# Mixing the channels of the first batch's first 24 pairs ahead of the node product, through DRAM

## What was changed

For the first 24 pairs of the first batch the channel product is taken before the node product. In the beginning each chunk of 16 nodes is loaded once, summed over time by VectorE, multiplied by the folded channel matrix on TensorE (six fp32 matmuls, the chunk as the stationary operand), copied back into its buffer by ACT and stored to DRAM; the first 24 pairs then load their transposed operand from there. In these pairs TensorE adds the bias with one further matmul per time step, VectorE scales straight out of PSUM, and POOL adds a plainly loaded `x`. `y_hi`, `y_lo`, the channel mix and the accumulating load are gone there. The second batch's sums over chunks move from TensorE's `fold_time` to POOL. The units of the second batch's making and search are other ones.

```diff
+FIRST = 24
+GROUPS = CN * 2 * FIRST // P
...
-MAKE_1 = [5, 8, 22, 26]
-SEARCH_1 = [20, 20, 38, 38]
-SPREAD_1 = [18, 18, 20, 20]
-MASK_1 = [38, 39, 59, 60]
+MAKE_1 = [2, 5, 20, 26]
+SEARCH_1 = [16, 16, 38, 38]
+SPREAD_1 = [22, 22, 20, 20]
+MASK_1 = [39, 40, 60, 61]
 PROJECT_H, PROJECT_WH = 45, 47
-PROJECT_WH_0 = 50
+PROJECT_H_1, PROJECT_WH_0 = 48, 50
+
+MIXED_EARLY = 11
...
+def mixing_at(b, u):
+    if b == -2:
+        return {53: [11], 54: [12]}.get(u, [])
+    early = {13: 0, 14: 2, 15: 11, 16: 13, 17: 15}
+    return [j for j in range(13, CHUNKS) if b == -1 and u == early.get(j, 17 + 2 * (j - 18))]
+
+
+def taking_at(b, u):
+    if b == -2:
+        return {47: [10], 56: [11], 59: [12]}.get(u, [])
+    return [j for j in range(13, CHUNKS) if b == -1 and u == (2 * (j - 13) if j < 18 else 13 + 2 * (j - 18))]
+
+
+def adding_at(b, u):
+    if b == -2:
+        return {45: [0, 1], 50: [2], 53: [3], 57: [4]}.get(u, [])
+    return [k for k in range(5, CHUNKS) if b == -1 and u == 2 * (k - 5)]
 

...
+        mixed = nc.dram_tensor("mixed_dram", (N, 2 * FIRST, C), F32).ap()
...
+        homes = [rest[:, 0:2, :], prob[:, 2:4, :], rest[:, 2:4, :]]
+        homes += [early[:, k, :, :] for k in (0, 1, 4, 5, 2, 3, 6, 7)]
+        homes += [early[:, k, :, :] for k in range(8, EARLY)]
+        homes += [o_sb[:, k, :, :] for k in range(OB)]
+        homes += [x_nat[:, k, :, :] for k in range(XN)]
+        homes += [xt_in[:, k, :, :, :].rearrange("p i s c -> p (i s c)").rearrange("p (s n) -> p s n", s=2) for k in range(XT)]
+        HOMES_A, HOMES_B = 3, 4
+        assert len(homes) == CHUNKS
+
+        def home(j):
+            return homes[j].rearrange("p s n -> p (s n)")
+
+        def mix_banks(j):
+            return ps_y[0] if j % 2 == 0 else ps_out
+
+        def first_banks(g):
+            return (ps_y[0], ps_y[1], ps_out)[g % 3]
+
+
+        added = bias_e
+
...
+            mixed_xt = mixed.rearrange("(i p) (q k) c -> q p i (k c)", p=P, k=2)
+            mixed_chunks = mixed.rearrange("(j n) (u g) c -> j (n u) (g c)", n=CN, g=GROUPS)
+
+            def load_first(j):
+                sp.dma_start(home(j), x_time[0, :, j * CN:(j + 1) * CN, :].rearrange("c n t -> c (n t)")).then_inc(first_in[j], 16)
+
+            def store_first(j):
+                sp.wait_ge(first_taken, j + 1)
+                landed = first_out_a if j < HOMES_A else first_out_b if j < HOMES_A + HOMES_B else first_out_c
+                sp.dma_start(mixed_chunks[j], home(j)[:, :GROUPS * P]).then_inc(landed, 16)
 
...
             def load_xt(g):
                 if g < STEPS:
                     if g >= XT:
                         sp.wait_ge(xl_ready, 2 * (g - XT + 1))
-                    sp.dma_start(xt_in[:, g % XT, :, :, :], xt_flat[g]).then_inc(xt_landed[g % XT], 16)
+                    if g < FIRST:
+                        sp.dma_start(xt_in[:, g % XT, :, :, :].rearrange("p i k c -> p i (k c)"), mixed_xt[g]).then_inc(xt_landed[g % XT], 16)
+                    else:
+                        sp.dma_start(xt_in[:, g % XT, :, :, :], xt_flat[g]).then_inc(xt_landed[g % XT], 16)
+
+            def load_x(g):
+                if g < FIRST:
+                    if g >= XN:
+                        sp.wait_ge(row_done, 2 * (g - XN + 1))
+                    sp.dma_start(x_nat[:, g % XN, :, :], x_flat[g]).then_inc(x_landed[g % XN], 16)
 
...
+            for j in range(STAGE, CHUNKS):
+                load_first(j)
+            sp.dma_start(emb_sb[:, :], emb).then_inc(tables_in, 16)
+            for dst, src in ((cw_sb, cw), (cwa_sb, cwa)):
+                sp.dma_start(dst[:, :, :], src.rearrange("(i p) m -> p i m", p=P)).then_inc(tables_in, 16)
+            for k in range(STAGE):
+                load_chunk(CHUNKS + k)
+            for j in range(CHUNKS):
+                store_first(j)
+                if j >= MIXED_EARLY:
+                    load_chunk(CHUNKS + STAGE + j - MIXED_EARLY)
+            for k in range(CHUNKS - MIXED_EARLY, CHUNKS - STAGE):
+                load_chunk(CHUNKS + STAGE + k)
+            sp.wait_ge(first_out_a, 16 * HOMES_A)
+            sp.wait_ge(first_out_b, 16 * HOMES_B)
+            sp.wait_ge(first_out_c, 16 * (CHUNKS - HOMES_A - HOMES_B))
+            for g in range(XT):
+                load_xt(g)
+            for g in range(XN):
+                load_x(g)
+            for k in range(STAGE):
+                load_chunk(2 * CHUNKS + k)
...
+                if 0 <= g - 2 < FIRST:
+                    store(g - 2)
+                    load_x(g - 2 + XN)
+                if g - 3 >= FIRST:
                     store(g - 3)
...
+            def mix_first(j):
+                pe.wait_ge(first_in[j], 16)
+                if j >= 2:
+                    pe.wait_ge(first_taken, j - 1)
+                columns = home(j).rearrange("p (n g) -> p g n", g=T * CN // P)
+                for k in range(GROUPS):
+                    last = nc.tensor.matmul(mix_banks(j)[:, k // 4, (k % 4) * P:(k % 4 + 1) * P], columns[:, k, :], pT[:, :], start=True, stop=True)
+                last.then_inc(first_mixed, 1)
 
             def project_h(r):
-                pe.wait_ge(summed, sums_done(r))
-                pe.wait_ge(relu_done, r * NT)
-                nc.tensor.matmul(ps_adj[:, 0, :], wT_sb[:, :], xs[:, :], start=True, stop=True).then_inc(h_ps, 1)
-
-            def fold_time(j):
-                c = CHUNKS + j
-                pe.wait_ge(staged[c % STAGE], 16 * (c // STAGE + 1))
-                for k in range(2):
-                    last = nc.tensor.matmul(ps_out[:, 0, :], wT_sb[:, :], stage_slots(c)[:, k, :], start=j == 0 and k == 0, stop=j == CHUNKS - 1 and k == 1)
-                last.then_inc(folded, 1)
+                if r == 1:
+                    pe.wait_ge(relu_done, NT)
+                    pe.wait_ge(added_0, CHUNKS - 1)
+                    pe.wait_ge(added_1, CHUNKS - 1)
+                    nc.tensor.matmul(ps_adj[:, 0, :], wT_sb[:, :], added[:, 0, :], start=True, stop=False)
+                    nc.tensor.matmul(ps_adj[:, 0, :], wT_sb[:, :], added[:, 1, :], start=False, stop=True).then_inc(h_ps, 1)
+                else:
+                    pe.wait_ge(summed, sums_done(r))
+                    pe.wait_ge(relu_done, r * NT)
+                    nc.tensor.matmul(ps_adj[:, 0, :], wT_sb[:, :], xs[:, :], start=True, stop=True).then_inc(h_ps, 1)
 
...
             def node(g, s):
                 b = g // PAIRS
                 pe.wait_ge(xl_ready, 2 * g + s + 1)
-                if s == 0 and g >= YP:
-                    pe.wait_ge(yl_ready, g - YP + 1)
-                o = ps_y[g % YP][:, s, :]
+                if s == 0 and 3 <= g < FIRST:
+                    pe.wait_ge(scaled_ready, g - 2)
+                elif s == 0 and FIRST <= g < FIRST + YP:
+                    pe.wait_ge(scaled_ready, max(k for k in range(FIRST) if k % 3 == g % YP) + 1)
+                elif s == 0 and g >= FIRST + YP:
+                    pe.wait_ge(yl_ready, g - FIRST - YP + 1)
+                o = first_banks(g)[:, s, :] if g < FIRST else ps_y[g % YP][:, s, :]
                 for i in range(NT):
                     if g % PAIRS == 0 and s == 0:
                         pe.wait_ge(alo_ready, b * NT + i + 1)
                     hi, lo = adj_hi[:, b % 2, i, :], adj_lo[:, b % 2, i, :]
-                    nc.tensor.matmul(o, xt_hi[:, g % XS, s, i, :], hi, start=i == 0, stop=False)
-                    nc.tensor.matmul(o, xt_hi[:, g % XS, s, i, :], lo, start=False, stop=False)
-                    last = nc.tensor.matmul(o, xt_lo[:, g % XS, s, i, :], hi, start=False, stop=i == NT - 1)
+                    nc.tensor.matmul(o, xt_hi[:, g % XS, i, s, :], hi, start=i == 0, stop=False)
+                    nc.tensor.matmul(o, xt_hi[:, g % XS, i, s, :], lo, start=False, stop=False)
+                    last = nc.tensor.matmul(o, xt_lo[:, g % XS, i, s, :], hi, start=False, stop=i == NT - 1 and g >= FIRST)
+                if g < FIRST:
+                    if g == 0 and s == 0:
+                        pe.wait_ge(sums_ready, 1)
+                    last = nc.tensor.matmul(o, pb_rows[0:96, :], column_sums[0:96, :], start=False, stop=True)
                 if s == 1:
                     last.then_inc(node_done, 1)
 
+            def sum_first():
+                pe.wait_ge(relu_done, NT)
+                pe.wait_ge(erow_ready, 2)
+                for i in range(NT):
+                    pe.wait_ge(alo_ready, i + 1)
+                    nc.tensor.matmul(ps_adj[:, 1, :], parts[:, :], adj_hi[:, 0, i, :], start=i == 0, stop=False)
+                    last = nc.tensor.matmul(ps_adj[:, 1, :], parts[:, :], adj_lo[:, 0, i, :], start=False, stop=i == NT - 1)
+                last.then_inc(sums_done_ps, 1)
+
             def sum_bias(b):
                 if b == 0:
-                    pe.wait_ge(relu_done, NT)
-                    pe.wait_ge(erow_ready, 2)
-                else:
-                    pe.wait_ge(relu_done, (b + 1) * NT + 2 if b + 1 < B else B * NT)
```

(119 more changed lines are left out.)

96 lines of the change are left out of this document (53 added, 43 removed).

## The computation

```python
xw = jnp.einsum('bcnt,dc->bdnt', x, W_w) + W_b[None, :, None, None]
x_in = jnp.transpose(xw, (0, 3, 2, 1))
h = x_in.sum(axis=1)
e = h @ a_vec[:c] + jnp.transpose(h @ a_vec[c:], (0, 2, 1))
adj_w = e * cw
adj1 = softmax(relu(jnp.einsum('btnc,mc->bnm', x_in, memory) * scale))
adj2 = softmax(relu(jnp.einsum('bnc,bmc->bnm', h, h) * scale))
adj_w = softmax(adj_w + (stack([adj1, adj2], -1) @ fc_w[0] + fc_b[0]) * cwa)
_, idx = jax.lax.top_k(adj_w, int(n * 0.8))
adj = adj_w * mask_of(idx)
xh = jnp.einsum('bcnt,bnm->bcmt', xw, adj)
xh = jnp.einsum('bcnt,cd->bdnt', xh, theta)
out = jnp.einsum('bcnt,dc->bdnt', xh, conv_w) + conv_b[None, :, None, None]
return out * emb + x
```

## Baseline

| | us | share |
|---|---|---|
| median of three runs | 2046.61 | |
| profiled execution, its own time | 2048.64 | |
| span of the profiled execution | 2046.8 | |
| TensorE matmul busy | 1913.4 | 93% |
| VectorE busy | 1689.4 | 83% |
| POOL busy | 1569.1 | 77% |
| ACT busy | 935.5 | 46% |

### Profiler output for the unedited kernel

How to read it: one execution, slowest core, us unless ns; L and a number is a source line. 1 busy time by engine, 2 the same in 40 slices (tenths; PEclk the granted TensorE clock), 3 DMA queues, 4 the chain that set the end, 5 groups by cost and what they waited for, 6 DMA issues and landing times.

```text
span 2046.8 us, 23949 instructions
## 1 busy us (share of the span) xinstructions
PE 1913.4 (93%) x8196; PEld 1544.8 (75%) x8196; DVE 1689.4 (83%) x2427; ACT 935.5 (46%) x1120; POOL 1569.1 (77%) x1316
## 2 busy tenths in 40 slices
PE   0959989999999999999999999999999999999997
PEld 0427867787887877878787878878778888888885
DVE  7796999999979998899979999799989787643333
ACT  0314534544454454545455554544546454444442
POOL 0105878888888788888888888887888898888886
PEclk9979989999999999999999999999999999999999
DMA  9847989799998999899998999899997889989997
GB/s 359 291 166 211 307 262 272 202 308 293 325 267 226 327 301 319 219 277 305 314 298 212 324 291 324 240 250 320 307 266 198 227 211 241 233 220 231 233 233 171
DMA packets 150073, 541.35 MB, mean 264 GB/s; under 512 B 17089, under 2 KB 17601, under 8 KB 149953
## 3 DMA queue, kind: packets, MB, share of 16 engines
q1 hardware_dynamic: 113088, 405.59, 56.9%
q0 software_dynamic: 36864, 134.23, 34.6%
HBM read 405.54 MB, written 134.22 MB: 264 GB/s over the span
## 4 chain that ended last, share of the span: by engine, by line
PE 58%; DVE 36%; issue 3%; DMA 2%; POOL 0%; ACT 0%; POOLq 0%; SPq 0%; DVEq 0%; ACTq 0%
PE ps_y L337 14%; PE ps_y L338 14%; PE ps_y L339 14%; DVE low L621 5%; DVE o_sb L683 5%; DVE xs L568 5%; DVE rest L630 5%; DVE y_lo L677 4%; PE ps_out L362 4%; PE ps_out L364 4%; PE ps_out L363 4%; DVE work L600 3%; DVE adj_lo L638 3%; DMA stage<-x_time_dram 2%; DVE prob L634 2%
## 5 line engine op out<-in xcount | busy, mean ns | idle before, releaser
L530 POOL TENSOR_TENSOR o_sb<-o_sb,x_nat 128x512 f32<-128x512 f32 x512 | 667.8, 1339 | 300.9 <-DVE o_sb L683 226.2
L337 PE MATMUL ps_y<-adj_hi,xt_hi 128*128 128x512 f32 x2048 | 804.1, 393 | 35.3 <-DVE adj_lo L638 35.3
L338 PE MATMUL ps_y<-adj_lo,xt_hi 128*128 128x512 f32 x2048 | 799.7, 390 | 0.0
L339 PE MATMUL ps_y<-adj_hi,xt_lo 128*128 128x512 f32 x2048 | 799.2, 390 | 0.0
L520 POOL TENSOR_TENSOR xt_lo<-xt_in,xt_hi 128x512 fp32r<-128x512 f32 x512 | 679.1, 1362 | 69.2 <-ACT xt_hi L474 69.1
L683 DVE TENSOR_TENSOR o_sb<-ps_out,emb_sb 128x1024 f32<-128x1024 f32 x256 | 311.8, 1218 | 304.1 <-PE ps_out L364 304.1
L486 ACT CAST y_hi<-ps_y 128x1024 fp32r<-128x1024 f32 x256 | 258.9, 1011 | 527.9 <-PE ps_y L339 527.9
L337 PEld LDWEIGHTS ps_y<-adj_hi,xt_hi 128*128 128x128 f32 x2048 | 386.5, 189 | 120.6 <-DVE adj_lo L638 38.5
L338 PEld LDWEIGHTS ps_y<-adj_lo,xt_hi 128*128 128x128 f32 x2048 | 386.4, 189 | 81.4 <-issue 1.4
L339 PEld LDWEIGHTS ps_y<-adj_hi,xt_lo 128*128 128x128 f32 x2048 | 386.2, 189 | 80.9
L480 ACT COPY x_nat<-bias_e 128x1024 f32<-128x1024 f32 x256 | 269.3, 1052 | 122.1 <-POOL o_sb L530 76.6
(11 more groups left out here) (89 smaller groups left out, 1119.1 us busy)
## 6 DMA issues: line engine op xcount, KB each, us to landing
xt_in<-xt_dram SPq DMA_DIRECT2D x256, 512.0 KB, 4.5
x_nat<-x_dram POOLq DMA_DIRECT2D x256, 512.0 KB, 7.8
out_dram<-o_sb SPq DMA_DIRECT2D x256, 512.0 KB, 4.9
stage<-x_time_dram SPq DMA_DIRECT2D x224, 512.0 KB, 8.4
stage<-x_dram SPq DMA_DIRECT2D x32, 512.0 KB, 4.5
cw_sb<-cw_dram SPq DMA_DIRECT2D x1, 1024.0 KB, 7.7
cwa_sb<-cwa_dram SPq DMA_DIRECT2D x1, 1024.0 KB, 10.0
memT_sb<-mem_t_dram SPq DMA_DIRECT2D x1, 256.0 KB, 5.7
```

What stands on the lines that cost most here:

```text
L337: nc.tensor.matmul(o, xt_hi[:, g % XS, s, i, :], hi, start=i == 0, stop=False)
L338: nc.tensor.matmul(o, xt_hi[:, g % XS, s, i, :], lo, start=False, stop=False)
L339: last = nc.tensor.matmul(o, xt_lo[:, g % XS, s, i, :], hi, start=False, stop=i == NT - 1)
L530: nc.gpsimd.tensor_tensor(o_sb[:, g % OB, s, :], o_sb[:, g % OB, s, :], x_nat[:, g % XN, s, :], ALU.add).then_inc(row_done, 1)
```

## A guess before measuring

VectorE bounds the kernel until about 157 us, then the first batch runs close to TensorE's pace and later batches are mostly TensorE's. Saving 26 us less 3 to 8 us nets about 21 us: 2025 us, range 2008 to 2042.

## Timing with the edit

Run time stayed within half a per cent, up by 0.33%.

The changed kernel takes 2058.23 us, the median of 20 runs (2053.15 to 2061.46), against 2050.77 us for the kernel before in as many runs: a ratio of 1.0033, with a 95% interval of 1.0025 to 1.0042. It is slower by a third of a per cent, where 2025 us, about 21 us less than the 2046.61 us of the first three runs, had been forecast. The profiled execution has a span of 2056.1 us, 9.3 us above the one before.

What follows compares the result with a forecast made beforehand.

Steps and rivals of the forecast that it cites:

- The saving: First batch's 24 changed pairs: 96 fewer matmuls give 21.7 us, plus 3 to 6 us of idle time, 26 us.
- The slow case: Start and first 24 pairs: early mixing delays first projection, mixed-operand loads limit pairs, 2060 us; slower by over 0.5%: 0.09.
- the charge for the beginning: Before first node matmul: stores sharing DMA with second batch's chunks and lost overlap delay node work, costing 3 to 8 us.
- lost overlap: At the start: node work no longer overlaps the last adj_lo; included in the 3 to 8 us charge.
- Later batches stay as they are: Batches after the second batch's start: mostly TensorE's, and expected unchanged.

## Afterwards

### Why the prediction was wrong

It forecast 2025 us from a saving of 26 us in the first batch, 3 to 8 us given back in the beginning, and no change behind. The time is 2058.23 us, against 2050.77 us for the kernel before.

**The saving was right, and too small.** It counted 96 fewer matmuls (21.7 us), 29 us less of VectorE and plain in place of accumulating loads, which were to take 3 to 6 us from TensorE's idle time. From the first node matmul to the second batch's bias the stage fell by 32.8 us, from 255.1 to 222.3. Busy times in the changed kernel and then in the kernel before, of this stage and of the part of it in which the first 24 pairs run (stretch, length, busy us and instructions of PE, PEld, DVE, ACT and POOL, granted clock, DMA share, GB/s):

```profile
186.68:409.01 222.33, 216.70 (x927) 175.50 (x926) 198.94 (x306) 81.22 (x111) 174.55 (x137) 0.98 0.85 285
...
187.00:345.00 158.00, 153.72 (x651) 124.44 (x651) 140.12 (x220) 46.15 (x65) 125.62 (x97) 0.98 0.91 324
```
```profile
156.85:411.93 255.08, 241.57 (x1026) 196.59 (x1027) 230.26 (x330) 126.28 (x158) 193.63 (x161) 0.97 0.88 254
...
157.00:345.00 188.00, 176.91 (x742) 143.74 (x743) 167.48 (x243) 89.87 (x111) 137.25 (x115) 0.95 0.90 270
```

In the stage 99 fewer matmuls at 0.2265 us are 22.4 us, as forecast; TensorE's idle time fell from 13.5 to 5.6 us, by 7.9 instead of 3 to 6; the remaining 2.5 us were not taken apart (the granted clock, which the sum left out, was 0.98 against 0.97). The 24 pairs fit into 158 us instead of 188; in them TensorE is busy 97% of the time against 94%, and DMA carries 324 GB/s at a share of 0.91 where it carried 270 at 0.90. The slow case that the prediction named was an early mixing that delays the first projection, and loads of the mixed operand that limit the pairs, at 2060 us. The 2058.23 us lie near it by chance, since neither happened: the loads took longer, 6.7 against 4.6 us to landing, and were covered; and the search, which stands behind that projection, begins within 0.4 us of where it did.

**The step that failed is the charge for the beginning, which came out at 29.8 us.** It charged 3 to 8 us, from 30 MB at 309 GB/s and 55 us on, that is an end at 152 us, and from the lost overlap with the last adj_lo; the lists of the engines stood in no term. The lost overlap did cost 1.9 us. The first pairs' loads were asked for at 154.86 us, near the 152, but by luck: DMA was busy only 72% of 100 to 150 us, and the stores had stood 66 us in all for ACT's copies. What set the start was the order in the engines' lists. The second batch's sums had moved to POOL, 62 adds of 1.35 us; POOL got its chunks late, because their loads stood in the queue behind stores that waited for ACT's copies; so the sums ended at 166.5 us, and VectorE, in the midst of the first batch's search, stood 15.65 us for the projection that needs them, 7.2 us for logits behind adds on POOL, and ran slower beside them. This is the main cause. With 27 of the 32 chunks of these sums left out, neither loaded nor added, the first node matmul came at 158.36 us and the kernel took 2032.23 us. With all the work in place and only the loads asked for earlier, POOL never waited for a chunk, the sums ended at 151.9 us, the first node matmul came 14.6 us sooner, and the kernel took 2045.64 us, 0.9968 of the kernel before. With the projection moved behind the search instead, the wait fell to 1.38 us and only 3 us were won, because the sums were as late and the mask operations took 7.20 us for two beside POOL. What is left after the earlier loads, 172.05 - 156.85 = 15.2 us, is a wait of 8.38 us, now for the length of POOL's own adds, some 5 us of slower VectorE operations and 1.9 us for the column sums. What the start would be with these sums still on TensorE was not run.

That the start was lost to the mixing and its stores by themselves is ruled out by the run without most of the sums: it had them all and started 1.5 us later than the kernel before. That DMA could not carry stores and chunks together is ruled out by the earlier loads, which moved the same bytes and left POOL without a wait.

**"Later batches stay as they are" failed as well.** Their instructions do, their pace does not: TensorE, never idle, began 1745 instead of 1766 matmuls between 1600 and 2000 us, and from the second batch's bias to the end the kernel lost 12.2 us.
**VectorE beside POOL.** The Trainium skill, page "SBUF — State Buffer", section "Who interferes with whom", says that a VectorE instruction with two inputs in SBUF contends with a GpSimd (here POOL) instruction that reads SBUF, and that one with at most one such input, outside the modes in which VectorE uses two ports, does not. The traces agree: beside POOL's adds adj_lo (two inputs) took 1217 ns against 688 in the kernel before, and 686 with most of the adds left out, while MAX8 (one input) took 685 against 684. The same section has TensorE waiting on no other engine; no run here tests whether the slower matmuls of the changed layout wait for one.

### What to carry to other kernels

When work moves to an engine with idle time, look for what now waits for its end, and where that wait stands in the other engines' lists: here the wait inside the search stopped VectorE for 15.65 us with all that stood behind. Moving the wait is not enough while the engine that it waits for ends as late: behind the search it was 1.38 us, and the start came only 3 us sooner. Follow the queue of DMA issues in order too; a load behind a store inherits the store's wait, and here asking for the loads five steps earlier was worth 13 us. And after a change to the allocation, compare the count of matmuls in a stretch that should be the same, before looking for a reason in the program.

### What the hardware showed that was not expected

- At a granted clock of 1.00 (2.4 GHz) the pace of TensorE depends on where its operands lie in SBUF: 229.2 ns a matmul in one layout, 227.0 when six tensors are moved by 32 bytes, 226.5 in the layout of before, also when that is moved by 32 bytes as a whole. Which relation of the places matters is open. The loss falls on fixed matmuls of each pair, around the change from the node product to the channel mix and back.
- A string of POOL operations without gaps can hold a two-input VectorE operation for several of its own lengths: a mask operation that takes 0.69 us undisturbed began at 167.88 us, beside POOL's last add and four splits, and took 6.60 us; it ended 0.55 us behind the last split (173.93 us), and the next one took 0.68 us.
